# The bias of the last layer: from TensorE's products to a value that ScalarE writes into the accumulator

## The edit

ScalarE writes bias / scale, taken from a bias row that a DMA spreads over all partitions, into an accumulator ahead of the products, and the products accumulate onto it. There are three accumulators in place of two; the small tile `p_m` now lies in the third. TensorE makes one small product into each half of each accumulator once at the start (`clear`). The three-part split of the bias and its DMAs are gone. All turns are written out, without a loop, on every engine. VectorE makes the constant directly behind the exponent.

```diff
+        NACC = 3
...
+        bias = sb("bias", [P, DIM], FP32)
...
-        p_m = pb("p_m", [P, 512], FP32)
-        acc = pb("acc", [P, 2, DIM], FP32)
+        acc = pb("acc", [P, NACC, DIM], FP32)
+        p_m = acc[:, NACC - 1, :]
...
         def turns(engine, body):
-            body(0)
-            with engine.Fori(1, TURNS) as i:
+            for i in range(TURNS):
                 body(i)
...
-            sp.dma_start(brow[:, 0, :], d["ffn_b"]).then_inc(bias_in, 16)
-            sp.wait_ge(bpart_ok, 1)
-            for i in range(3):
-                sp.dma_start(bst[i:i + 1, :], bpart[:, i, :]).then_inc(bst_in, 16)
+            sp.dma_start(bias[:, :], d["ffn_b"].to_broadcast([P, DIM])).then_inc(bias_in, 16)
...
+            def bias_set(n):
+                if n == 0:
+                    act.wait_ge(bias_in, 16)
+                    act.wait_ge(scale_inv, 1)
+                if n >= NACC:
+                    act.wait_ge(o_ready, n - NACC + 1)
+                else:
+                    act.wait_ge(cleared, n + 1)
+                nc.scalar.activation(acc[:, n % NACC, :], bias[:, :], ACT.Copy, scale=cm[:, 2:3]).then_inc(preset, 1)
...
                     if not (static(i, 0) and j < 2):
                         qt_copy(*((i, j - 2) if j >= 2 else (i - 1, j + UN - 2)))
+                    if not (static(i, 0) and j < 1):
+                        bias_set(i * UN + j - 1)
...
+            def clear(a):
+                for h in range(2):
+                    c = nc.tensor.matmul(acc[:, a, h * HD:(h + 1) * HD], wq[0:1, 0, 0:P], wq[0:1, 0, 0:HD],
+                                         start=True, stop=True)
+                c.then_inc(cleared, 1)
...
             def products(i, j):
-                pe.wait_ge(qt_ready, i * UN + (j + 1))
-                if not (static(i, 0) and j < 2):
-                    pe.wait_ge(o_ready, i * UN + (j - 1))
-                for n in range(2):
+                n = i * UN + j
+                pe.wait_ge(qt_ready, n + 1)
+                pe.wait_ge(preset, n + 1)
+                for h in range(2):
                     for k in range(KT):
-                        nc.tensor.matmul(acc[:, j % 2, n * HD:(n + 1) * HD], qt[:, j % 2, k, :],
-                                         wq[:, k, n * HD:(n + 1) * HD], start=k == 0, stop=False)
-                    if static(i, 0) and j == 0 and n == 0:
-                        pe.wait_ge(bst_in, 48)
-                        pe.wait_ge(ones3_ok, 1)
-
-                    t = nc.tensor.matmul(acc[:, j % 2, n * HD:(n + 1) * HD], ones3[:, :], bst[:, n * HD:(n + 1) * HD],
-                                         start=False, stop=True)
+                        t = nc.tensor.matmul(acc[:, n % NACC, h * HD:(h + 1) * HD], qt[:, j % 2, k, :],
+                                             wq[:, k, h * HD:(h + 1) * HD], start=False, stop=k == KT - 1,
+                                             skip_group_check=True)
                 t.then_inc(acc_ready, 1)
...
-            def bias_parts():
...
+            dve.wait_ge(scale_ok, 1)
+            nc.vector.reciprocal(cm[:, 2:3], cm[:, 3:4]).then_inc(scale_inv, 1)
...
                     exponent(i, j)
+                    constant(i, j)
                     if not (static(i, 0) and j < 1):
                         gi, gj = (i, j - 1) if j >= 1 else (i - 1, UN - 1)
                         rounded(gi, gj)
-                    constant(i, j)
-                    if static(i, 0) and j == 0:
-                        bias_parts()
```

More of the change, by code:

```diff
@@ L902, in ffn_stage @@
         o = sb("o", [P, OP, DIM], FP32)
-        p_m = pb("p_m", [P, 512], FP32)
         qp = pb("qp", [P, 2, KT * P], BF16)
-        acc = pb("acc", [P, 2, DIM], FP32)
+        acc = pb("acc", [P, NACC, DIM], FP32)
+        p_m = acc[:, NACC - 1, :]
         names = ("identb_ok bias_in var_ok std_ok cm_ok row_done max_ok bc_done ones_ok scale_ok dve_chain h2_used "
-                 "v_ready hb_ready q_ready qp_ready qt_ready acc_ready o_ready").split()
+                 "v_ready hb_ready q_ready qp_ready qt_ready acc_ready o_ready scale_inv preset cleared").split()
         (identb_ok, bias_in, var_ok, std_ok, cm_ok, row_done, max_ok, bc_done, ones_ok, scale_ok, dve_chain, _,
-         v_ready, hb_ready, q_ready, qp_ready, qt_ready, acc_ready, o_ready) = (sem("f_" + n) for n in names)
+         v_ready, hb_ready, q_ready, qp_ready, qt_ready, acc_ready, o_ready, scale_inv, preset, cleared) = (sem("f_" + n) for n in names)
         h2_in = [sem(f"f_h2_in{j}") for j in range(UN)]
@@ L912, in ffn_stage @@
         e_done = sem("f_e_done")
-        m_ready, w_ready, bpart_ok, bst_in, ones3_ok = (sem("f_" + n) for n in ("m_ready", "w_ready", "bpart_ok", "bst_in", "ones3_ok"))
+        m_ready, w_ready = (sem("f_" + n) for n in ("m_ready", "w_ready"))
         block = ctx.enter_context(nc.Block())
@@ L988, in body @@
                         load(i + 1, j - 4)
[L990 to L996, removed]
+            for i in range(TURNS):
+                body(i, i == TURNS - 1)
             qt_copy(TURNS - 1, UN - 2)
+            bias_set(BATCH - 1)
             qt_copy(TURNS - 1, UN - 1)
@@ L1001, in _ @@
         def _(pe):
+            def clear(a):
[3 more added lines that the diff above has]
+                c.then_inc(cleared, 1)
+            for a in range(NACC - 1):
+                clear(a)
             pe.wait_ge(cm_ok, 1)
@@ L1006, in _ @@
             nc.tensor.matmul(p_m[:, P:P + 1], ones[0:1, :], row[0:1, 0:1], start=True, stop=True).then_inc(bc_done, 1)
+            pe.wait_ge(scale_ok, 1)
+            clear(NACC - 1)
             pe.wait_ge(identb_ok, 1)
@@ L1106, in output @@
                     dve.wait_ge(o_out[j % OP], i * (16 * UN // OP) + 16 * (j // OP))
-                nc.vector.scalar_tensor_tensor(o[:, j % OP, :], acc[:, j % 2, :], cm[:, 3:4], h2[:, j, :],
+                nc.vector.scalar_tensor_tensor(o[:, j % OP, :], acc[:, (i * UN + j) % NACC, :], cm[:, 3:4], h2[:, j, :],
                                                ALU.mult, ALU.add).then_inc(o_ready, 1)
```

## The program it belongs to

```python
h = _L0_tok_ref(x, ...)
h = h + _L0_attn_ref(_layernorm(h), ...)
h = h + _L0_ffn_ref(_layernorm(h), weight, bias)

def _L0_ffn_ref(x, weight, bias):            # x: (64, 128, 1024), weight: (1024, 1024)
    fp8_x, x_inv_scale = quantize_tensorwise(xm)          # one scale for the whole tensor
    fp8_wt, w_inv_scale = quantize_tensorwise(weight.T)
    acc = jnp.matmul(fp8_x.astype(jnp.float32), fp8_wt.astype(jnp.float32))
    out = acc * (x_inv_scale * w_inv_scale) + bias.astype(jnp.float32)
    return out.reshape(out_shape).astype(x.dtype)
```

## The kernel as it stood

| | before |
|---|---|
| median of 3 runs | 2954.75 us (2953.77 to 2954.93) |
| the profiled execution: its time, its span | 2955.37 us, 2953.6 us |
| granted TensorE clock, mean of the span; from 2660 to 2900 us | 0.98; 1.00 |
| TensorE busy from 2660 to 2900 us | all of it |
| last layer, mean of one on VectorE: exponent, constant, subtraction, output | 791, 681, 1214, 1283 ns |
| last layer, mean of one on ScalarE: `v` (SBUF to SBUF), `qt` (PSUM to SBUF) | 1241, 1024 ns |
| last layer, GpSimd's add | 2353 ns |
| DMA share and rate from 2700 to 2900 us | 0.62 to 0.66; 213 to 227 GB/s |

### Its profile

One profiled execution on the slowest core, in us unless ns is written; L12 is line 12 of the kernel. 1 busy time (PEld: TensorE's weight loads), 2 busy tenths in 40 slices (PEclk: granted clock), 3 DMA queues, 4 the chain that ended last, 5 costly groups with the idle time before them and its releaser, 6 DMA issues. The chain is left out here.

```text
span 2953.6 us, 54709 instructions
## 1 busy us (share of the span) xinstructions
PE 2693.5 (91%) x20242; PEld 1883.9 (64%) x20242; DVE 2767.7 (94%) x1662; ACT 2189.4 (74%) x3950; POOL 2618.9 (89%) x923
## 2 busy tenths in 40 slices
PE   1799999999998989898999999999989899949999
PEld 1566767667676767676767667666767676734443
DVE  6899999999999999999999999999999999967776
ACT  2769796978787887878796969787878878634443
POOL 2699999999999999999999999999999998945453
PEclk9899999999999999999999999999999999979999
DMA  4002020201010110202020202010110102026664
GB/s 138 1 2 87 2 87 2 87 2 62 27 58 30 39 49 4 85 2 88 2 87 2 87 2 87 2 58 30 50 38 25 63 2 86 1 104 224 217 223 170
DMA packets 43563, 178.07 MB, mean 60 GB/s; under 512 B 7273, under 2 KB 9073, under 8 KB 35122
## 3 DMA queue, kind: packets, MB, share of 16 engines
q1 hardware_dynamic: 29714, 136.36, 12.6%
q10 hardware_dynamic: 11552, 37.85, 3.9%
q0 software_dynamic: 2048, 0.53, 0.5%
HBM read 106.01 MB, written 67.63 MB: 59 GB/s over the span
## 5 line engine op out<-in xcount | busy, mean ns | idle before, releaser
L422 POOL TENSOR_TENSOR s_hs<-s_hs,cbc 128x2048 f32<-128x2048 f32 x512 | 2306.8, 4552 | 70.4 <-DVE s_hs L797 63.5
L797 DVE TENSOR_TENSOR_SCAN s_hs<-da,slot 128x1024 f32<-128x1024 f32 x1024 | 2255.8, 2264 | 32.6 <-PE slot L628 24.2
L509 ACT ACTIVATE da<-dtt,s_aneg 128x508 f32<-128x508 f32 x2048 | 1282.7, 706 | 25.8 <-DVE s_hs L797 23.5
L628 PE MATMUL slot<-diag,u_tok 64*128 64x256 f32 x8192 | 1175.4, 406 | 111.7 <-DVE s_hs L797 104.8
L657 PE MATMUL yp<-s_ident,s_hs 128*128 128x128 f32 x8192 | 1119.1, 280 | 13.5 <-POOL s_hs L422 12.6
L657 PEld LDWEIGHTS yp<-s_ident,s_hs 128*128 128x128 f32 x8192 | 884.7, 142 | 313.7 <-issue 252.1
L628 PEld LDWEIGHTS slot<-diag,u_tok 64*128 64x128 f32 x8192 | 713.3, 188 | 386.5 <-DVE s_hs L797 228.4
L948 POOL TENSOR_TENSOR w<-v,m 128x1024 f32<-128x1024 f32 x64 | 150.5, 2352 | 180.6 <-DVE m L1095 180.6
L459 ACT ACTIVATE ez<-pp,knee 128x1024 f32<-128x1024 f32 x64 | 71.2, 1112 | 252.5 <-PE pp L665 252.5
L529 ACT ACTIVATE diag<-id,bmat 128x64 f32<-128x64 f32 x1024 | 250.4, 335 | 0.0
L1023 PE MATMUL acc<-s_wq,qt 128*128 128x512 bf16 x1024 | 244.3, 382 | 0.0
(11 more groups left out here) (153 smaller groups left out, 1326.3 us busy)
## 6 DMA issues: line engine op xcount, KB each, us to landing
cbc<-c_scratch SPq DMA_DIRECT2D x64, 1024.0 KB, 4.7
h_scratch<-h2o SPq DMA_DIRECT2D x16, 2048.0 KB, 7.3
h_in<-h_scratch ACTq DMA_DIRECT2D x64, 512.0 KB, 4.4
out_h<-o SPq DMA_DIRECT2D x64, 512.0 KB, 4.2
s_hs<-in_ffn_wT ACTq DMA_DIRECT2D x8, 512.0 KB, 9.2
s_eraw<-in_lora_down,s_idcur POOLq DMA_INDIRECT x64, 3.6
s_wst<-part SPq DMA_DIRECT2D x6, 129.5 KB
c_scratch<-ct SPq DMA_DIRECT2D x16, 32.0 KB, 1.6
```

The costliest lines, as they stand in the source:

```text
L422: nc.gpsimd.tensor_tensor(h, h, cbc[:, 4 * n:4 * n + 4, :].rearrange("p n (b t) -> p b n t", b=GB), ALU.mult).then_inc(p_ready, 1)
L509: m = nc.scalar.activation(da[:, gi % NDA, :, i, 1:SEQ], dtt[:, (k // 2) % 2, k % 2, :].rearrange("p (b t) -> p b t", b=GB)[:, :, 1:SEQ], ...
L628: m = nc.tensor.matmul(to[:, :, half * HALF:(half + 1) * HALF], ut[rows, (k // 2) % 2, 2 * pr + half, (k % 2) * P:(k % 2 + 1) * P], diag[r ...
L797: nc.vector.tensor_tensor_scan(hs[:, u % NHS, :], da[:, (u // 2) % NDA, 2 * (u % 2):2 * (u % 2) + 2, :, :].rearrange("p b n t -> p (b n t) ...
```

## Forecast, written ahead of the run

TensorE was taken to set the last layer's pace, 4.75 us a block. 2954.75 - 38 (bias products) - 4.5 (start) + 2 (VectorE) gave some 2914 us, stated as 2913, 8 in 10 between 2904 and 2927.

## Measured

Faster: a run takes 0.53% less time than it did.

The changed kernel took 2936.95 us (median of 5 runs, 2936.62 to 2940.85) against 2953.77 us before (5 runs, 2952.04 to 2954.93). The ratio is 0.9947, with a 95% interval from 0.9935 to 0.9958: faster by 0.5%, some 17 us, where 41 us were forecast.

What follows compares the result with a forecast made beforehand.

Steps and rivals of the forecast that it cites:

- VectorE is not the limit: Last layer: 75.7 us of VectorE's idle time end with an accumulator, over 1.1 us for each of 64 blocks.
- VectorE's four operations to 3.9 us: Last layer, each block: VectorE's four operations add up to 3.9 us, close behind TensorE's 4.11 us.
- the 2 us allowed for VectorE: Last layer: 2 us in all added to the forecast time, as VectorE comes close behind TensorE.
- Subtraction and output lie between constant and next exponent: Steady order of the last layer: these two operations give GpSimd's add 2.5 us, just enough, before the next exponent.
- the way to a slower kernel: Each exponent beside GpSimd's add takes 2.87 us instead of 0.7, block about 6.1, kernel some 3040 us; slower: chance 0.05.
- Both bias products gone: TensorE's path, last layer: at most 0.64 us saved a block, reckoned as 0.6, or 38 us over 64 blocks.
- The old order would form a loop near 4.4 us: With the constant behind the subtraction, constant, GpSimd's 2.35 us add and subtraction loop near 4.4 us; reorder needed.
- Four to five microseconds at the start: Start of the last layer: bias parts leave VectorE, an exponent meets GpSimd's add; 4 to 5 us gained.
- The 2.77 us counted for the scaling of the bias: Start of the last layer: VectorE's scaling of the bias alone took 2.77 us, which the change removes.

## Review

### Why the prediction was right about the direction and wrong about the size

**The main cause.** The forecast was a gain of 41 us, and 17 us came, since VectorE and GpSimd hardly work side by side in this layer: of VectorE's four operations only the output ran freely beside GpSimd's add. The constant, the subtraction, GpSimd's add and the exponent ran one after the other: in the changed kernel the add ended 2.22 us after the subtraction (its record of 3.27 us begins earlier, and holds a wait), and the exponent ended 0.55 us after the add, recorded at 1.66 us in place of 0.69. With 0.61 us from the start of the constant to that of the subtraction, 1.22 us for the subtraction and 0.04 us to the next constant that is 4.64 us a block, and 4.632 us was measured over 39 blocks. When GpSimd added only half of each block, and everything else stayed, the exponent fell to 0.68 us, the block to 3.96 us and the kernel to 2895.93 us. So half of the add, taken out of VectorE's way, was worth 41 us.

The Trainium skill, page "SBUF — State Buffer", section "Who interferes with whom", states that VectorE and GpSimd share a pair of ports as an exclusive lock: whoever issues first holds it for the whole instruction, and a VectorE operation with two SBUF inputs contends with a GpSimd operation that reads SBUF. The trace agrees: the add went on only as the 1.22 us subtraction (two SBUF inputs) ended, and with VectorE's old order put back it ran its 2.37 us undisturbed beside the output, which has one input in PSUM.

The Trainium skill, page "VectorE: DVE Perf Modes", section "Mode 2×_2P — use both read ports for one tensor", states that an fp32 tensor_scalar can use both read ports, and a tensor_tensor cannot. The exponent, which is a tensor_scalar, took 0.69 us for 1024 values against the subtraction's 1.22, and was held until the add had ended in all kernels whose add was still at work; that this int32 operation uses that mode is inferred from its 0.69 us and the page, and no run here shows it; the holding is the trace's.

**VectorE is not the limit, since 1.1 us a block of its time ends with an accumulator.** This is the step that failed. The wait was real, but in the kernel before it lay inside GpSimd's add:

```profile
2782.31 2.35 POOL L948 TENSOR_TENSOR w<-v,m 128x1024 f32<-128x1024 f32 x1 [2.37 <-DVE m L1095]
...
2783.43 1.28 DVE L1107 SCALAR_TENSOR_TENSOR o<-acc,cm,h_in 128x1024 f32<-128x1024 f32 x1 [1.20 <-PE acc L1029]
...
2784.63 0.68 DVE L1089 TENSOR_SCALAR e<-v 128x1024 int32<-128x1024 int32 x1
```

The add ended at 2784.66 us, and an exponent begun earlier would have been held until then, as the one of 2.87 us at the start of the layer was, which ended 0.54 us after its add. TensorE at 4.747 us and the loop of VectorE and GpSimd were level: with the bias products taken away and VectorE's old order kept, the block still took 4.733 us and the kernel 2946.1 us. Summing VectorE's four operations to 3.9 us left GpSimd's add out of the sum, and the 2 us allowed for VectorE stood where some 41 us were lost. That the steady state gained at all, 0.115 us a block, is the difference of two paces of which the forecast had worked out only TensorE's; in this the direction was luck.

**Subtraction and output lie between constant and next exponent, 2.5 us, just enough for the add.** Wrong: the add does not run beside the subtraction. Only the output (1.28 us) hides under it. The prediction had seen an exponent take 2.87 us beside an add at the start, and named that collision, at 2.87 us for every block, as the way to a slower kernel; it came in part, with 1.66 us in the steady state.

**Both bias products gone save about 0.6 us a block on TensorE.** Right in kind, and low: with half of GpSimd's add left out, TensorE was busy 49.68 of 50 us again and the block was 0.79 us shorter (4.747 to 3.96). That gain was there, but 0.115 us of it reached the time.

**The old order would form a loop near 4.4 us, so the reorder is needed.** The reorder is needed, and the loop was mis-sized: 4.733 us, since the exponent is held as well. The new order alone, with the bias products in place, left the kernel at 2953.82 us; bias and order had to come together to get from 4.75 to 4.63.

**Four to five microseconds at the start.** A little high: the stretch from the scales to the first product shrank by 3.9 us. The 2.77 us counted for the scaling of the bias was itself a held duration. It began at 2630.22 us, beside GpSimd's first add, and ended at 2632.99, 0.54 us after that add:

```profile
2630.11 2.34 POOL L948 TENSOR_TENSOR w<-v,m 128x1024 f32<-128x1024 f32 x1 [24.71 <-DVE m L1095]
```

Of the 17 us, 64 times 0.115 or 7.4 us came from the steady state and 3.9 us from the start. In the profiled executions some 3 us more lie behind the first product, beyond the steady pace, in the first two blocks and the last three, where the products did not wait for VectorE's subtraction; the rest is within the scatter of the untouched scan.

### What to carry to other kernels

Before taking work off the busiest engine, add up the operations of the next two engines that cannot run at the same time, as one chain; an engine's wait is slack only if something else could have run in it. A duration that varies for one shape, as the exponent's 0.69 and 2.87 us at the start, is a sign of it: look at what the other engine did in the long ones. And order changes little where the sum stays: the two orders gave 4.73 and 4.63 us.

### What the runs showed of the hardware that was not expected

An instruction that is held up by another engine is recorded as busy, not as waiting: VectorE stood at 49.62 of 50 us busy in the changed kernel while 0.97 us of each exponent was waiting, and GpSimd's add of 512 values was recorded at 2.19 us, nearly as long as a free add of 1024 (2.37 us). The end of the held exponent was the same 0.55 us behind the end of the add whether it had started 1.1 us ahead of it (the changed kernel) or 1.3 us (VectorE's old order put back).

With half of GpSimd's add left out, sixteen products without bias products took 3.46 us from their start to the transposes in one block of two (3.55 in the other), 0.216 us each; in the kernel before, eight took 1.83 us, 0.229 each. So the two bias products cost more than their own 0.64 us a block; why was not looked into.
